# A selective scan in one decoder layer: states transposed on TensorE, scaled by C at eviction, and summed with tokens on partitions

### What does this kernel compute?

```python
dA = jnp.exp(delta[..., None] * A)
dBx = delta[..., None] * Bm[:, :, None, :] * xc[..., None]
def step(h, inp):
    dA_t, dBx_t, c_t = inp
    h = dA_t * h + dBx_t
    y = jnp.einsum('bdn,bn->bd', h, c_t)
    return (h, y)
...
y = _selective_scan(xc, delta, A, Bm, Cm)
y = y + xc * D_param
y = y * jax.nn.silu(z)
return y @ W_out
```

### Which lines change?

C is turned in the first stage so that tokens lie on partitions (`s_ct`), and silu(z) is projected straight into that layout. In the scan stage TensorE transposes each state by quarters of 128 tokens (four 128x128 turns fill one of two PSUM banks). For quarters 0 to 2 ScalarE evicts the bank with C[n] as a scale for each partition, and TensorE adds the result to y in PSUM through the identity; quarter 3 is scaled and added on VectorE, into `c_acc` in SBUF. Carry copies move from ScalarE to GpSimd. The gate is done by quarters, and its result transposed back before the projection. The spread rows of C and their constant are gone, and the order of work on VectorE and ScalarE goes by slots of one scan.

```diff
-        s_sel = sb("s_sel", [2 * STATE, STATE, P])
+        s_ct = sb("s_ct", [P, TILES, STATE])
...
-        c_bc = ar.take(2, CHUNK, parts=2 * STATE)
...
-        c_yt = ar.take(DG * CHUNK)
+        HSRING = 4
+        c_hs = ar.take(HSRING, CHUNK)
+        c_acc = ar.take(CHUNK)
+        c_yg = ar.take(QT, INNER)
+        c_yt = ar.take(QT, DG, P)
...
-        OUT, CROW, DA, DA_BANKS = 0, 1, 2, 2
+        C_SET = 3 * 16
+        OUT, YT, DA, DA_BANKS, HT = 0, 1, 4, 2, 6
+        BY_ACT = QT - 1
+        Y_AFTER = (3, 4, 6, 7)
...
+        def turn_no(c, n, q):
+            return n * QT + q + outputs_turned(c, n)
+        def turned(c, n, q):
+            return turned_before(c) + (turn_no(c, n, q) + 1)
+        def acted(c, n, q):
+            return acted_before(c) + (n * BY_ACT + q + outputs_turned(c, n) + 1)
...
-                        wait_from_one(sp, c_yt_ok, c)
+                        wait_from_one(sp, c_yg_ok, c * QT)
...
                     wait_apart(pool, c_scan_ok, (c * STATE + n) * DG, ld_x[0], 2 * 16)
+                    if n >= 2 or not first_chunk(c):
+                        kept = (n - 2) % STATE
+                        nc.gpsimd.tensor_copy(c_carry[:, 1, kept, :], c_h[:, kept % HSLOTS, :, CHUNK - 1]
+                                              ).then_inc(c_carry_ok, 1)
...
+            def a_c_columns(c):
+                act.wait_ge(a_cp_ok, c + 1)
+                nc.scalar.copy(s_ct[:, bass.ds(c * QT, QT), :],
+                               psum[:, 6, 0:QT * CT_COLS].rearrange("p (q n) -> p q n", q=QT)[:, :, STATE:]).then_inc(a_ct_ok, 1)
...
+            def c_scaled(c, n, q):
+                act.wait_ge(c_turn_ok, turned(c, n, q))
+                k = n * BY_ACT + q
+                wait_from_one(act, c_sum_ok, c * (STATE * BY_ACT) + (k + 1 - HSRING))
+                nc.scalar.activation(c_hs[:, k % HSRING, :], psum[:, HT + turn_no(c, n, q) % 2, :], ACT.Identity,
+                                     scale=s_ct[:, bass.ds(c * QT + q, 1), n]).then_inc(c_act_ok, 1)
+            def c_output_kept(c, q):
+                act.wait_ge(c_turn_ok, output_turned(c, q))
+                nc.scalar.copy(flat(c_yt[:, q]), psum[:, HT + output_turn_no(c, q) % 2, :]).then_inc(c_act_ok, 1)
+            def c_late(c, slot, first):
+                for q in range(BY_ACT):
+                    back = slot - 7 - q
+                    if back % QT == 0:
+                        n = back // QT
+                        if n >= 0:
+                            c_scaled(c, n, q)
+                        elif not first:
+                            c_scaled(c - 1, n + STATE, q)
+                        if n in Y_AFTER and q == BY_ACT - 1 and not first:
+                            c_output_kept(c, Y_AFTER.index(n))
+            def c_states(c):
                 act.wait_ge(c_ld, (c + 1) * C_SET)
-                def keep_states(n):
-                    act.wait_ge(c_scan_ok, (c * STATE + n + 2) * DG)
-                    nc.scalar.copy(c_carry[:, 1, n, :], c_h[:, n % HSLOTS, :, CHUNK - 1]).then_inc(c_carry_ok, 1)
                 for n in range(STATE):
                     for g in range(DG):
 
                         wait_apart(act, c_scan_ok, c * (STATE * DG) + (n * DG + g + 1 + DG - DA_BANKS), ld_a, A_SET)
                         nc.scalar.activation(psum[:, DA + g % DA_BANKS, :], c_delta[:, c % 2, g * CHUNK:(g + 1) * CHUNK], ACT.Exp,
                                              scale=a_neg[:, g, n:n + 1]).then_inc(c_da_ok, 1)
-                    if n:
-                        keep_states(n - 1)
-                keep_states(STATE - 1)
+                        c_late(c, n * DG + g, first_chunk(c))
+            c_states(0)
+            with act.Fori(1, CHUNKS) as c:
+                c_states(c)
+            for slot in range(STATE * DG, STATE * DG + 7):
+                for q in range(BY_ACT):
+                    if (slot - 7 - q) % QT == 0 and (slot - 7 - q) // QT < STATE:
+                        c_scaled(CHUNKS - 1, (slot - 7 - q) // QT, q)
+            for q in range(QT):
+                c_output_kept(CHUNKS, q)
...
                 mm(psum[:, 7, :], s_ones[dr, :], a_bc[dr, :], start=True, stop=True).then_inc(a_dr_ok, 1)
+                for q in range(QT):
+                    ins = turn(psum[:, 6, q * CT_COLS:(q + 1) * CT_COLS], a_bc[0:2 * STATE, q * P:(q + 1) * P],
+                               s_ident[0:2 * STATE, 0:2 * STATE])
+                ins.then_inc(a_cp_ok, 1)
...
-                        ins = mm(psum[:, 2 + m % 4, :], s_win[:, k, m * P:(m + 1) * P], a_xnT[:, k, :],
-                                 start=(k == 0), stop=(k == KD - 1))
+                        if m < DG:
+                            ins = mm(psum[:, 2 + m % 4, :], s_win[:, k, m * P:(m + 1) * P], a_xnT[:, k, :],
+                                     start=(k == 0), stop=(k == KD - 1))
+                        else:
+                            ins = mm(psum[:, 2 + m % 4, :], a_xnT[:, k, (m - DG) * P:(m - DG + 1) * P], s_win[:, k, INNER:],
+                                     start=(k == 0), stop=(k == KD - 1))
                     ins.then_inc(a_xz_ok, 1)
...
-            C_OUTPUT = (0, 2, 8, 10)
+            pe.wait_ge(a_ct_ok, CHUNKS)
+            D_AFTER = (10, 12, 14)
+            def c_transposed(c, n, q):
+                wait_apart(pe, c_scan_ok, c * (STATE * DG) + (n + 2) * DG, ld_a, A_SET)
+                if n or q >= 2:
+                    if q == 1 and turn_no(c, n, q) - turn_no(c, n, 0) == 1 and n and n - 1 not in Y_AFTER or (
+                            q == 1 and first_chunk(c) and n):
+                        pe.wait_ge(c_acc_ok, c * STATE + n)
+                    elif q == 1:
+                        pe.wait_ge(c_act_ok, output_acted(c, Y_AFTER.index(n - 1)))
+                    elif q == 0 and n - 1 in Y_AFTER and not first_chunk(c):
+                        pe.wait_ge(c_acc_ok, c * STATE + n)
+                    elif q == 0:
+                        pe.wait_ge(c_act_ok, acted(c, n - 1, BY_ACT - 1))
+                    else:
+                        pe.wait_ge(c_act_ok, acted(c, n, q - 2))
+                elif not first_chunk(c):
+                    if q == 0:
+                        pe.wait_ge(c_act_ok, acted_before(c))
+                    else:
+                        pe.wait_ge(c_acc_ok, c * STATE)
+                for g in range(DG):
+                    ins = turn(psum[:, HT + turn_no(c, n, q) % 2, g * P:(g + 1) * P],
+                               c_h[:, n % HSLOTS, g, q * P:(q + 1) * P], s_ident[:, :])
+                ins.then_inc(c_turn_ok, 1)
+            def c_output_transposed(c, q):
+                if last_turned(c):
+                    if q == 0:
+                        pe.wait_ge(c_act_ok, acted_before(c))
+                    elif q == 1:
+                        pe.wait_ge(c_acc_ok, c * STATE)
+                    else:
+                        pe.wait_ge(c_act_ok, output_acted(c, q - 2))
+                else:
+                    pe.wait_ge(c_act_ok, acted(c, Y_AFTER[q], BY_ACT - 1))
+                pe.wait_ge(c_yg_ok, (c - 1) * QT + (q + 1))
+                for g in range(DG):
+                    ins = turn(psum[:, HT + output_turn_no(c, q) % 2, g * P:(g + 1) * P],
+                               c_yg[:, q, g * P:(g + 1) * P], s_ident[:, :])
+                ins.then_inc(c_turn_ok, 1)
+            def c_skip(kept, q, bank, start):
+                for g in range(DG):
+                    ins = mm(psum[:, bank, g * P:(g + 1) * P], c_xc[:, kept, g * CHUNK + q * P:g * CHUNK + (q + 1) * P],
+                             c_diag[:, g, :], start=start, stop=start)
+                return ins
+            def c_summed(c, kept, n, q):
+                if n == 0 and not first_chunk(c):
+                    pe.wait_ge(c_yg_ok, (c - 1) * QT + (q + 1))
+                pe.wait_ge(c_act_ok, acted(c, n, q))
+                mm(psum[:, YT + q, :], s_ident[:, :], c_hs[:, (n * BY_ACT + q) % HSRING, :], start=(n == 0),
+                   stop=(n == STATE - 1)).then_inc(c_sum_ok, 1)
+                if n == D_AFTER[q]:
+                    c_skip(kept, q, YT + q, False)
 
             def c_output(c, q):
 
+                pe.wait_ge(c_act_ok, output_acted(c, q))
                 if q == 0:
-                    pe.wait_ge(c_yt_ok, c + 1)
-                if q % 2 == 0:
-                    wait_from_one(pe, c_res_ok, c * 2 + q // 2)
+                    if last_turned(c):
+                        pe.wait_ge(c_res_ok, (CHUNKS - 1) * 2)
+                    else:
+                        pe.wait_ge(c_kept_ok, c + 1)
+                if q == 2:
+                    pe.wait_ge(c_res_ok, (c - 1) * 2 + 1)
                 for g in range(DG):
-                    ins = mm(psum[:, OUT, (q % 2) * D:(q % 2 + 1) * D],
-                             c_yt[:, g * CHUNK + q * P:g * CHUNK + (q + 1) * P], s_wout[:, g, :],
```

(211 more changed lines are left out.)

### What does the profiler show before the change?

How to read it: one execution, slowest core, us unless ns; L and a number is a source line. 1 busy time by engine, 2 the same in 40 slices (tenths; PEclk the granted TensorE clock), 3 DMA queues, 4 the chain that set the end, 5 groups by cost and what they waited for, 6 DMA issues and landing times.

```text
span 2570.2 us, 35797 instructions
## 1 busy us (share of the span) xinstructions
PE 1966.3 (77%) x7098; PEld 1161.3 (45%) x7099; DVE 1744.2 (68%) x3240; ACT 1021.5 (40%) x2087; POOL 1223.4 (48%) x820
## 2 busy tenths in 40 slices
PE   6983887888888878887999456465589999999900
PEld 2331233333333333334888333233268887788700
DVE  5886999999999999995666684333323333333378
ACT  3684444434444434442454103222235555455500
POOL 0003767576666667560111117777745555455500
PEclk9995889888888989888999557787889999999955
DMA  4334121212121221224950302323256667755487
GB/s 148 131 153 175 54 87 37 85 38 83 37 87 48 75 82 38 87 57 157 340 177 0 103 0 95 107 103 107 103 159 204 206 194 215 226 164 158 138 304 288
DMA packets 167829, 324.62 MB, mean 126 GB/s; under 512 B 21681, under 2 KB 112818, under 8 KB 156754
## 3 DMA queue, kind: packets, MB, share of 16 engines
q1 hardware_dynamic: 88546, 168.73, 20.4%
q10 hardware_dynamic: 51600, 78.91, 10.4%
q0 software_dynamic: 27648, 76.58, 8.3%
HBM read 174.46 MB, written 149.69 MB: 126 GB/s over the span
## 4 chain that ended last, share of the span: by engine, by line
PE 38%; DVE 29%; issue 12%; POOL 10%; DMA 4%; ACT 4%; DVEq 1%; ACTq 0%; SPq 0%; POOLq 0%
DVE arena L1235 16%; PE psum L1057 10%; POOL d_rows L553 9%; DVE arena L1244 5%; PE psum L1069 5%; PE psum L819 4%; PE psum L1050 3%; DMA arena<-d_outs 2%; PE psum L927 2%; PE psum L943 2%; ACT psum L647 2%; PE psum L874 2%; PE psum L880 2%; PE psum L1063 1%; PE psum L919 1%
## 5 line engine op out<-in xcount | busy, mean ns | idle before, releaser
L506 POOL TENSOR_TENSOR arena<-arena 128x2048 f32<-128x2048 f32 x128 | 578.7, 4522 | 301.8 <-DVE arena L1235 189.7
L1235 DVE TENSOR_TENSOR_SCAN arena<-psum,arena 128x512 f32<-128x512 f32 x512 | 613.5, 1259 | 10.4 <-POOL arena L506 10.3
L647 ACT ACTIVATE psum<-arena,a_neg 128x512 f32 x512 | 353.5, 691 | 540.0 <-DVE arena L1235 539.9
L880 PE MATMUL psum<-arena,s_ident 128*128 128x512 f32 x1024 | 540.7, 678 | 0.0
L560 POOL DMA_INDIRECT d_outs<-arena x320 | 306.8, 959 | 259.5 <-issue 128.7
L880 PEld LDWEIGHTS psum<-arena,s_ident 128*128 128x128 f32 x1024 | 210.2, 215 | 328.6 <-issue 328.6
L1057 PE MATMUL psum<-arena 128*128 x1280 | 335.2, 385 | 11.7 <-DMA arena<-in_experts 9.9
L1525 DVE TENSOR_TENSOR arena<-arena,psum 128x128 f32<-128x128 f32 x320 | 91.9, 287 | 336.4 <-ACT arena L756 324.1
L1244 DVE TENSOR_TENSOR arena<-arena,psum 128x2048 f32<-128x2048 f32 x128 | 289.5, 2262 | 13.4 <-PE psum L868 10.9
L553 POOL DMA_INDIRECT d_rows<-arena x256 | 248.4, 970 | 91.6 <-issue 81.1
L868 PE MATMUL psum<-arena,s_sel 32*128 (+1 forms) x256 | 149.9, 666 | 165.2 <-DVE arena L1244 137.7
(11 more groups left out here) (176 smaller groups left out, 2531.1 us busy)
## 6 DMA issues: line engine op xcount, KB each, us to landing
d_rows<-arena SPq DMA_DIRECT2D x40, 1056.0 KB, 11.7
arena<-d_rows ACTq DMA_DIRECT2D x320, 132.0 KB, 2.4
arena<-d_bc SPq DMA_DIRECT2D x128, 256.0 KB, 3.2
arena<-d_outs ACTq DMA_DIRECT2D x32, 1024.0 KB, 7.2
arena<-in_experts SPq DMA_DIRECT2D x64, 384.0 KB
arena<-d_delta SPq DMA_DIRECT2D x9, 1024.0 KB, 4.8
arena<-d_xc SPq DMA_DIRECT2D x9, 1024.0 KB, 7.9
arena<-d_sz SPq DMA_DIRECT2D x9, 1024.0 KB, 6.7
```

The lines of the kernel that those rows point to most:

```text
L506: nc.gpsimd.tensor_tensor(c_dbx[:, n % 2, :].rearrange("p (g t) -> p g t", g=DG), c_u[:, c % 2, :].rearrange("p (g t) -> p g t", g=DG), b, ...
L647: nc.scalar.activation(psum[:, DA + g % DA_BANKS, :], c_delta[:, c % 2, g * CHUNK:(g + 1) * CHUNK], ACT.Exp, scale=a_neg[:, g, n:n + 1]).t ...
L880: ins = mm(psum[:, 4 + g, :], s_ident[:, :], c_h[:, n % HSLOTS, g, :], start=False, stop=(n == STATE - 1))
L1235: nc.vector.tensor_tensor_scan(c_h[:, n % HSLOTS, g, :], psum[:, DA + g % DA_BANKS, :], c_dbx[:, n % 2, g * CHUNK:(g + 1) * CHUNK], c_carr ...
```

### How fast was the old version?

| | |
|---|---|
| time, median of 3 runs | 2570.04 us (2569.94 to 2571.05) |
| the profiled execution's own time | 2572.03 us, span 2570.2 us |
| first and last start of a scan (L1235, 512 scans) | 238.2 and 1161.8 us |
| busy from 228 to 1168 us (940 us) | DVE 916.3, PE 767.0, POOL 622.9, ACT 379.3 us |
| granted clock of TensorE in that stretch | 0.89 of full speed |

### What was expected?

VectorE was taken to bound the scan stage: 5.85 us per state plus 0.3 for waits gives 6.1 to 6.2, saving about 1.1 us over 128 states, 140 us; forecast 2430 us, range 2385 to 2485.

### Faster or slower?

The edit saved 5.6% of the run time.

The changed kernel takes 2426.03 us (2425.79 to 2427.29, 4 runs) against 2570.55 us: a ratio of 0.9438, 95% interval 0.9421 to 0.9454, or 144.5 us less. The forecast was 2430.

A forecast was written before the change was run, and what follows sets the result against it.

The forecast's parts named there:

- everything waited on the gate at the chunk's end: Scan stage, chunk's end: the change removes the gate on which everything waited; no separate size given.
- VectorE's term: Scan stage, per state: four scans 4.75, multiply-add 0.7, gate, output and moments 0.4; VectorE needs 5.85 us.
- The allowance for waits: Scan stage: 0.3 us per state added for two PSUM banks handed round between TensorE, ScalarE and VectorE.
- its warning that an eviction can hold back an exponential: Scan stage, ScalarE: working in order, an eviction can hold back the next exponential; no separate size given.
- 4.5 us per state: Scan stage, ScalarE: four exponentials of 0.69 and three scaled evictions of about 0.58, 4.5 us per state.
- 5.2 us per state: Scan stage, GpSimd: 4.52 us product plus carry copy and its share of input products, about 5.2 us per state.
- 5.6 us per state at full clock: Scan stage, TensorE: transposes 2.2, sums 2.6, skip, turned outputs and projection 0.8; 5.6 us per state.
- the slow version of this term: Scan stage, TensorE: 6.3 us per state at the 0.89 clock granted before the change.
- The way to the other side: Scan stage, TensorE: mostly 1.2 GHz, about 11 us per state, kernel about 3060 us; chance of slower 0.05.

### Why was the prediction right?

**Main cause.** The kernel is 144.5 us faster because VectorE, which was busy 912.7 of the scan stage's 924.9 us, lost 183.2 us of work; 44.0 us of that came back as new idle time, so the stage became 139.2 us shorter. Its product of 128x2048 with C (2.26 us for each of 128 states, 289.5 us) became one multiply-add of 128x512 (0.73 us, 93.0 us). Of these 196.5 us, the scans' slightly longer time (619.4 against 613.5 us) and the gates in quarters (18.0 against 15.8) with the copy of the skip term (5.3) took about 13 back. That VectorE's work is the cause was tested in the old kernel: with its product cut to a quarter and nothing else changed it took 2395.9 us in one run instead of 2570.55, 175 us less. So neither the new layout nor the gate's new place is needed for a gain of this size. TensorE's higher clock is not the cause either: in the old stage VectorE waited for TensorE 9.6 us in all. The prediction said that everything waited on the gate at the chunk's end; TensorE did (34.2 us at 7 gates), VectorE did not.

**VectorE's term** was put at 5.85 us per state (4.75 for four scans, 0.7 for the multiply-add, 0.4 for the rest). Measured: 729.5 / 128 = 5.70, and a plain state, one in which no output of the previous chunk is turned, took 5.36 from one multiply-add to the next. Counted from start to start, four scans took 4.72 us and the multiply-add 0.64 (it lasts 0.727, but the next scan starts before it ends); gate, output, moments and the copy of the skip term took 42.1 / 128 = 0.33. Each of the three was a little high, by 0.15 together.

**The allowance for waits** was 0.3 us per state, without a row behind it, ascribed to two PSUM banks handed round among three engines. The idle time was 56.2 / 128 = 0.44. The size was near; the cause was only half named. With ScalarE's loop over chunks written out, the kernel took 2404.6 us instead of 2426.0: 21.5 us hung on ScalarE's six jumps back, which the prediction did not have. The register arithmetic that went with the loop is not the larger part, since the loop's entry, which has the arithmetic and no jump, shows no such gap. With ScalarE's copies of the turned output moved behind the next exponential, it took 2411.8: 14.2 us came from an in-order engine standing at a copy that TensorE had not yet turned. That is a hand-over of the kind that the prediction named, with its warning that an eviction can hold back an exponential; here it was a copy that did. With both it took 2392.5, and VectorE was busy 729.8 of the stage's 754.0 us. The two misses, 0.15 too much for VectorE and 0.14 too little for waits, cancelled, so 6.1 to 6.2 us per state met 784.4 / 128 = 6.13. That the forecast of 2430 came within 4 us of 2426.0 is therefore in part luck.

**ScalarE** was put at 4.5 us per state; busy, it was 575.3 / 128 = 4.49. The scaled eviction was 0.67 us instead of the 0.58 taken from a plain copy of the same size; that did not raise the sum, as instructions that follow at once overlap (they start 0.57 us apart).

**GpSimd** was put at 5.2 us per state; it was 632.9 / 128 = 4.94, and VectorE waited for it only 5.3 us.

**TensorE** was put at 5.6 us per state at full clock, 6.3 at the 0.89 granted before. Busy, it was 697.5 / 128 = 5.45, and the granted clock rose to 0.97, so the slow version of this term did not come. By groups the transposes took 313.0 / 128 = 2.4 us where 2.2 was said and the sums 403.1 / 128 = 3.1 where 2.6 was said; they overlap, so they can't be added. With the sums cut to a quarter (165 us less busy) the kernel took 2407.6 us, 18 us less: TensorE delays some hand-overs but does not set the stage.

**The way to the other side** (transposes and sums mostly at 1.2 GHz, about 3060 us) did not happen. The stage stood at 0.97 of 2.4 GHz with 2048 state transposes in it. TensorE was idle for 88.1 us of the stage, against 168.5 us before, when it waited 134.7 us for the products with C and 34.2 us for the gates. Pauses of about 3 us were left at ScalarE's jumps: behind the one of 3.32 us up to 724.00 the granted clock was 0.50 (1.2 GHz) from 724 to 726 us and 1.00 again from 728. The Trainium skill, TensorE: Matmul & The Clock Gate, Part 4: PE-mode transpose, states that the full clock doesn't engage for transposes. This trace, where packs of transposes alternate with sums (four packs and three sums per state), had it nearly all the time; with the sums shortened to a quarter the granted clock was 0.93. A stage of transposes alone was not run.

**What was wrong after the result was known.** That VectorE alone still limits the changed stage did not hold. With its multiply-add cut to an eighth (0.26 us instead of 0.73, 59 us less work) the kernel took 2411.1 us, 15 us less where 50 to 75 were expected. Some plain states fell from 5.36 to 4.89 us, but a state with a turned output took 6.05 against 6.04, and VectorE's waits for ScalarE and GpSimd grew by 32 us.

**Left open:** which engine would set the stage if the last waits went too; what exactly ScalarE waits for at its jump; and the 4.2 us that the part behind the scans gained.

### What carries over to other kernels?

Where one engine is busy 99% of a stage, a cut in its work is worth its full time only until the next engine's order shows: here 183 us of relief gave 139 us. Count the relief in the bound engine's rows, then ask at which instructions the engines that take over the work will stand in order, and what comes behind them there; a copy that waits for another engine belongs behind, not ahead of, the instruction that feeds the critical one (14 us here). Look at a feeder engine's loop jumps too: before the change VectorE never waited for ScalarE, which jumped once per chunk as well; after it the six jumps cost 21.5 us.

### What did the runs show of the hardware?

- At each of its loop's six jumps ScalarE stood 2.1 to 2.4 us, then 1.0 to 1.2 us more. At one of them VectorE waited 1.86 and 1.09 us for it. Writing the loop out gave 21.5 us; at the loop's entry, without a jump, there was no such gap.
- A stage of 128x128 transposes and 128x512 sums in turn ran at a granted clock of 0.97 with TensorE idle 88.1 of 785.7 us, against 0.89 with fewer and longer matmuls and TensorE idle 168.5 of 924.9 us. Behind a pause of 3.32 us the clock was 0.50 for the next 2 us, in the changed kernel.
- Four weight loads of one pack of transposes took 0.42 us together, about 0.11 us each, and the pack 0.66 us, while a transpose's own mean in the trace is 282 ns: matmul means overlap and can't be added up.
- ScalarE's eviction with a scale for each partition took 673 ns, a plain copy of the same 128x512 from PSUM 586 ns.
